# Staging gather indices in twelve small copies instead of one

### What does this kernel compute?

```python
# layer 1 (the weighted pass)
message = segment_sum(x[src] * w, dst, num_segments=n)
h = x @ W_node + b_node + (message @ W_edge + b_edge)
return h @ W_mlp + b_mlp

# layer 3, twice (the attention passes)
h = (x @ W).reshape(N, HEADS, HEAD_DIM)
e = leaky_relu(alpha_s[src] + alpha_d[dst])
ex = exp(e - segment_max(e, dst)[dst])
out = segment_sum(h[src] * (ex / segment_sum(ex, dst)[dst]), dst) + b
```

### What was edited?

In place of one copy of 24 columns behind the second supertile of a group, a copy of two columns stands behind every second gather of the whole group. The wait for the other group's rows, once for all three supertiles ahead of the copy, stands now at the start of each supertile, for one supertile. Only the twelfth copy counts up `idx_staged`.

```diff
+    STAGED = 2
+
     def gather_groups(pool, S, table, idx, rows, stage_idx, freed, lead):
...
                 for u in range(U):
                     slot = U * g + u
                     pool.wait_ge(freed, START + 2 * U * i + slot - lead)
+                    if not first or g == 1:
+                        slot_rows_in(pool, U * (1 - g) + u, i + g - 1)
                     hold(pool, held)
                     for j in range(SLOTS):
                         pool.indirect_dma_start(
                             out=rows[:, slot, j, :], out_offset=None, in_=table,
                             in_offset=bass.IndirectOffsetOnAxis(ap=stage_idx[:, g, u * SLOTS + j:u * SLOTS + j + 1], axis=0),
                         ).then_inc(slot_landed[slot], 16)
-                    if u == 1:
-                        if not first or g == 1:
-                            for n in range(U):
-                                slot_rows_in(pool, U * (1 - g) + n, i + g - 1)
-                        hold(pool, held)
-                        nc.gpsimd.tensor_copy(stage_idx[:, 1 - g, :],
-                                              idx[:, ds((q + 1) * U * SLOTS, U * SLOTS)]).then_inc(S["idx_staged"], 1)
+                        if j % STAGED == STAGED - 1:
+                            n = u * SLOTS + j + 1 - STAGED
+                            last = nc.gpsimd.tensor_copy(stage_idx[:, 1 - g, n:n + STAGED], idx[:, ds((q + 1) * U * SLOTS + n, STAGED)])
+                last.then_inc(S["idx_staged"], 1)
```

### What does the profiler show before the change?

One profiled execution on the slowest core, in us unless ns is written; L12 is line 12 of the kernel. 1 busy time (PEld: TensorE's weight loads), 2 busy tenths in 40 slices (PEclk: granted clock), 3 DMA queues, 4 the chain that ended last, 5 costly groups with the idle time before them and its releaser, 6 DMA issues. The chain is left out here.

```text
span 8338.1 us, 116388 instructions
## 1 busy us (share of the span) xinstructions
PE 6031.4 (72%) x25078; PEld 4503.3 (54%) x25079; DVE 5118.4 (61%) x8812; ACT 2189.8 (26%) x5049; POOL 4113.8 (49%) x4373
## 2 busy tenths in 40 slices
PE   3987777777463566559999999994678775677775
PEld 1545555655332444436666666663566664466664
DVE  3118888888424333336666666666576766577776
ACT  0222222222130000013333333333333332233332
POOL 0005555555004777754444444440676773477773
PEclk9998888888776777779999999997677876677777
DMA  2237677677302333334444444441455552455553
GB/s 89 100 118 215 208 209 211 208 210 202 87 0 85 104 106 105 104 92 125 125 123 121 121 122 125 125 122 37 141 148 153 150 151 72 123 151 157 149 156 97
DMA packets 439678, 1093.31 MB, mean 131 GB/s; under 512 B 102452, under 2 KB 177296, under 8 KB 439410
## 3 DMA queue, kind: packets, MB, share of 16 engines
q0 software_dynamic: 249344, 763.23, 33.1%
q1 hardware_dynamic: 190180, 328.60, 11.7%
HBM read 1009.55 MB, written 81.94 MB: 131 GB/s over the span
## 5 line engine op out<-in xcount | busy, mean ns | idle before, releaser
L781 POOL DMA_INDIRECT st_rows<-g_table,st_stage_idx x1632 | 1562.5, 957 | 608.6 <-issue 465.1
L2504 PE MATMUL st_psM<-st_msg,st_hot 128*128 128x273 f32 x3264 | 1002.2, 470 | 342.5 <-DVE st_msg L2339 342.1
L882 POOL DMA_INDIRECT st_rows<-kv_table,st_stage_idx x832 | 807.5, 971 | 680.6 <-PE st_psM L1226 400.5
L2504 PEld LDWEIGHTS st_psM<-st_msg,st_hot 128*128 128x128 f32 x3264 | 735.8, 231 | 574.8 <-DVE st_msg L2339 290.6
L712 POOL DMA_INDIRECT st_rows<-p_table,st_stage_idx x816 | 845.8, 1037 | 303.0 <-issue 220.4
L781 POOL DMA_INDIRECT st_rows<-h_table,st_stage_idx x816 | 828.2, 1015 | 244.3 <-issue 237.5
L1727 DVE TENSOR_TENSOR st_pre<-st_psP,st_rows 128x512 f32<-128x512 f32 x816 | 523.5, 682 | 567.2 <-PE st_psP L1825 381.1
L1831 PE MATMUL st_psC<-st_w,st_rT 128*128 128x256 f32 x3264 | 814.7, 392 | 0.0
L1831 PEld LDWEIGHTS st_psC<-st_w,st_rT 128*128 128x128 f32 x3264 | 587.3, 190 | 373.7 <-ACT st_rT L1792 230.5
L1629 PE MATMUL st_psM<-st_rows,st_hot 128*128 128x256 f32 x1632 | 483.7, 466 | 358.3 <-issue 222.1
L2490 PE MATMUL st_psE<-st_side_alpha,st_hotrow 128*128 128x16 f32 x3264 | 610.8, 342 | 103.2 <-issue 70.2
(11 more groups left out here) (407 smaller groups left out, 10152.4 us busy)
## 6 DMA issues: line engine op xcount, KB each, us to landing
st_dst_row<-in_dst_row SPq DMA_DIRECT2D x310, 512.0 KB, 5.8
kv_table<-st_rows_out SPq DMA_DIRECT2D x25, 1560.0 KB, 5.6
st_ea<-in_ea SPq DMA_DIRECT2D x103, 256.0 KB, 3.9
st_rows<-g_table,st_stage_idx POOLq DMA_INDIRECT x1632
st_pens<-pen_table SPq DMA_DIRECT2D x208, 72.0 KB
st_rows<-kv_table,st_stage_idx POOLq DMA_INDIRECT x832, 5.0
st_rows<-h_table,st_stage_idx POOLq DMA_INDIRECT x816
st_rows<-p_table,st_stage_idx POOLq DMA_INDIRECT x816, 3.8
```

What stands on the lines that cost most here:

```text
L781: pool.indirect_dma_start(out=rows[:, slot, j, :], out_offset=None, in_=table, in_offset=bass.IndirectOffsetOnAxis(ap=stage_idx[:, g, u * ...
L882: pool.indirect_dma_start(out=rows[:, slot, j, :], out_offset=None, in_=kv_table, in_offset=bass.IndirectOffsetOnAxis(ap=stage_idx[:, g, u ...
L2504: last = nc.tensor.matmul(out[:, 0:MSG_W], onehots[:, j, :], msg[:, n, j, :], start=(j == 0), stop=(j == SLOTS - 1))
```

### What were the times without the change?

| | |
|---|---|
| time, median of 3 | 8346.87 us (8346.52 to 8349.0) |
| profiled execution | 8340.01 us, span 8338.1 us |
| PE busy | 6031.4 us (72%) |
| VectorE (DVE) busy | 5118.4 us (61%) |
| ScalarE (ACT) busy | 2189.8 us (26%) |
| GpSimd (POOL) busy | 4113.8 us (49%) |
| DMA | 1093.31 MB, mean 131 GB/s |
| gathers in `gather_groups` (L781) | 816 from h_table, 1,632 from g_table |

### What was predicted before the run?

GpSimd was taken to bound the gather passes: 70 to 95, plus 35 to 55, less 10 to 15, about +115 us on GpSimd, some +90 reaching the end. Predicted 8,437 us, range 8,375 to 8,495.

### Faster or slower?

The kernel now needs 1.5% more time.

The kernel after takes 8478.63 us (median of 8 runs, 8474.12 to 8482.78), the kernel before 8348.69 beside it: 1.0154 times as long, 95% interval 1.0143 to 1.0165, or +130 us. The profiled execution took 8485.11 us, its span is 8483.3.

The account below looks back on a forecast made before the run.

Parts of the forecast that it names:

- GpSimd sets the pace: Three passes calling gather_groups run at GpSimd's pace, one gather every 1.25 us; the weighted pass takes all of a delay.
- A plain small copy costs 0.03 to 0.05 us, 35 to 55 in all: Between two gathers: a small copy costs about 0.35 less the 0.30 gap; 1,122 of them 35 to 55 us.
- The 10 to 15 us that the 102 wide copies were to give back: GpSimd, gather passes: removing 102 copies of 24 columns, which mostly filled gaps, returns 10 to 15 us.
- The drain costs 70 to 95 us over three passes: Last copy right ahead of the idx_staged wait: 0.70 us per group, up to 0.22 in the gather; 102 groups.
- A third of the attention passes' share is lost in their waits for VectorE: Attention passes: GpSimd's 131 us of waits for VectorE absorb roughly a third; some +90 us reach the end.
- The rival for a faster kernel: Gather passes: the wide copy stretches its neighbours, narrow ones don't; 30 us come back over 102 groups, 8,315 us; faster 5%.

### Why was the prediction right, and where its steps were not?

Forecast were 8,437 us in a range of 8,375 to 8,495, slower with 89%; measured 8478.63, +130 us. The direction and the range held, but the middle of the forecast, +90, was 40 us short, and its parts were not the measured ones: it has about 38 us for the weighted pass and some 50 for both attention passes, and the trace shows 97 and 43.

**The main cause of the slowdown** is that GpSimd sets the pace of the weighted pass, and the change puts 12 small copies per group and a wait on it, of which the copies also meet VectorE. Of the 97 us of that pass:

- 41 us are hold-ups by VectorE's operations that read two tensors from SBUF, 40 of them in the copies: the gathers lost 56 us to these operations before the change as well as after it. With these operations reading one of them from PSUM (the other on-chip memory, into which TensorE writes its sums), the pass fell from 1183 to 1081 us, and in the kernel before from 1086 to 1024: 102 against 61 us. Copies of two columns took up to 1.2 us beside them, and at most 0.28 once one input lay in PSUM.
- 29 us are the drain: the last copy of a group now stands right ahead of the wait for it, and the next gather starts 0.97 us behind its end instead of 0.30 behind the gather before. A single wide copy moved to that place, alone, cost this pass 28.8 us.
- The remaining 27 us, by subtraction, are the small copies themselves: 11 of each group's 12, 374 in the pass, at about 0.07 us. The twelfth is in the drain.

**GpSimd sets the pace**: right for the weighted pass, which lengthened by all that was added. The attention passes took up part.

**A plain small copy costs 0.03 to 0.05 us, 35 to 55 in all**: undersized. The copy filled the gap as forecast (0.19 us, and 0.15 left of a gap of 0.30), but the gather behind one takes 0.97 us rather than 0.95, and two gathers with a copy between take 2.57 us from start to start instead of 2.50: about 0.07 for each copy. The 10 to 15 us that the 102 wide copies were to give back were not measured by themselves.

**The drain costs 70 to 95 us over three passes**: the mechanism and the size for one group were right, the gap was 0.97 us and 29 us in 34 groups. Its reach was wrong. Two thirds of the attention passes' share, 31 to 42 us, were forecast to reach the end; the single late copy cost these passes 2.0 and 3.1 us. There GpSimd waits for free row buffers anyway, and what it waits for its own copy it seems no longer to wait for VectorE.

**A third of the attention passes' share is lost in their waits for VectorE**: about right as a whole, +18.2 and +24.8 us where some 50 were forecast. In the second, copies went from 7.6 to 83.1 us and gathers from 782.2 to 791.0, and idle time from 294.6 to 235.1. GpSimd's wait for VectorE, 131.0 us in both passes before, was 82.9 after: 48 us were absorbed. Why the first pass lengthened less than the second was not tried.

**The step that failed** is the one that costed a small copy by its undisturbed duration. A copy of 0.61 us was read in the weighted pass and used only for the rival, as a fault of wide copies. It is no matter of width: what holds a copy up is that it meets one of VectorE's operations, and with twelve starts per group in place of one that happened 100 times instead of 14. The missing 41 us and the drain that cost the attention passes almost nothing stood on opposite sides. That the measured time fell into a range 120 us wide owes something to this, and so to luck.

**The rival for a faster kernel** (wide copies stretch their neighbours, 30 us come back) was wrong: narrow copies were held up 100 times in the pass, with 45 us in all, wide ones in the kernel before 14 times with 6.

Taking the wait away alone, by moving each small copy one gather earlier, removed 30 us of idle time from the weighted pass and gave back only 13.5: gathers took 15 us and copies 2 us more. So the parts are not independent. How long an instruction is held up depends on where VectorE's operations fall against it; that this shift of phase is the reason is argued from the counts of long gathers (33 before, 43 after), not isolated.

### What carries over to other kernels?

When an engine issues gathers back to back, a small instruction of its own hides in the gap only as far as that gap goes, and it becomes one more place where another engine can hold it up; read the longest durations of that form, not the median, and see what the other engine does at that time. Put the last instruction that a wait depends on well ahead of the wait, where the engine sets the pace. And look for VectorE operations with two SBUF inputs beside a GpSimd-bound stage: moving one input to PSUM gave 61 us in the weighted pass of the kernel before. The kernel's time fell by 36, as the first attention pass took 34 us more (next section).

### What did the runs show of the hardware?

- A two-input VectorE operation on SBUF (1.22 us) delays GpSimd's indirect DMA too, not only its copies: 0.95 to as much as 2.01 us. With one input in PSUM it takes 1.22 us as well, and the longest gather of that pass in the kernel before went from 2.00 to 1.20.
- The cost of a copy hardly depends on its width here: 0.19 us for 2 columns, 0.19 for 8, 0.21 for 24.
- With one input of the weighted pass's VectorE operations in PSUM, the first attention pass, unchanged, took 34 us more in the kernel before (1102.2 to 1135.8) and 25 in the kernel after (1120.4 to 1145.5), the second did not. VectorE's waits in the stretch from 5800 to 7100 us (total, times, longest) rose in two places with nothing named that it waited for; of the kernel before, then of it with the operands moved:

```profile
DVE st_diff L2359 <- issue: 20.4, 33, 0.9
DVE st_et L2267 <- issue: 11.2, 3, 5.8
```

```profile
DVE st_diff L2364 <- issue: 79.3, 33, 5.2
DVE st_et L2272 <- issue: 55.5, 10, 7.7
```

  The same 33 starts of the first waited 59 us more, and the second 44; VectorE's wait for gathered rows fell by 64 (173.7 to 110.0). Moving the operands makes VectorE's program longer ahead of this loop; whether where the loop's code then lies is the reason was not tried.
